# Cross-attention and a ternary feed-forward layer: another order of the first loads and of TensorE's first work

## What was changed

SyncE loads token tiles 0 and 1 ahead of the keys' weights and the first context, and tiles 2 and 3 ahead of the values' weights. TensorE turns tiles 0 and 1 ahead of the first keys, tile 2 between keys and values, and tile 3 between the second and the third piece of the first values. ScalarE's copies follow the same order. VectorE's program is the same.

```diff
+            load_x(0)
+            load_x(1)
             sp.dma_start(wk_sb[:, :, :], wk.rearrange("(c p) n -> p c n", p=P)).then_inc(wk_in, 16)
             load_ctx(0)
-            load_x(0)
+            load_x(2)
+            load_x(3)
             sp.dma_start(wv_sb[:, :, :], wv.rearrange("(c p) n -> p c n", p=P)).then_inc(wv_in, 16)
-            for t in range(1, 4):
-                load_x(t)
             sp.dma_start(wqo, wq.rearrange("(c p) n -> p c n", p=P)).then_inc(wq_in, 16)
...
+            copy_xt(0)
+            copy_xt(1)
             k_high(0)
+            copy_xt(2)
+            copy_xt(3)
             v_copy(0, V_BANK0)
-            for t in range(4):
-                copy_xt(t)
...
-            def values(b, to_bank=KV):
+            def values(b, to_bank=KV, chunks=range(NC)):
...
-                for k in range(NC):
+                for k in chunks:
                     for c in range(KD):
                         last = pe.matmul(bank[to_bank][0:KC, k * P:(k + 1) * P], ctx_sb[:, b % 2, c, k * KC:(k + 1) * KC],
                                          wv_sb[:, c, :], start=(c == 0), stop=(c == KD - 1))
-                last.then_inc(v_done, 1)
+                if chunks[-1] == NC - 1:
+                    last.then_inc(v_done, 1)
...
+            pe.wait_ge(id_in, 16)
+            turn_x(0)
+            turn_x(1)
             pe.wait_ge(wk_in, 16)
             keys(0)
+            turn_x(2)
             pe.wait_ge(wv_in, 16)
-            values(0, V_BANK0)
-            pe.wait_ge(id_in, 16)
-            for t in range(4):
-                turn_x(t)
+            values(0, V_BANK0, (0, 1))
+            turn_x(3)
+            values(0, V_BANK0, (2,))
             pe.wait_ge(wq_in, 16)
             pe.wait_ge(xt_copied, 4)
             for n in range(R):
```

## The computation

```
Q = LN(x) @ Wq / sqrt(32)          # 16 heads of 32
K = ctx @ Wk;  V = ctx @ Wv        # 4 groups, each for 4 heads
w = softmax(Q K^T + slope[h] * (key - query), masked)
x = x + (w V) @ Wo
gate, up = split(LN(x) @ ternary(w_gate_up)^T)     # 2048 each, bf16 groups of 64
h = silu(gate) * up
x = x + (h / rms(h)) @ ternary(w_proj)^T
```

## The kernel as it stood

| | |
|---|---|
| time, median of 3 runs | 385.93 us (385.48 to 387.06) |
| profiled execution | 387.24 us, span 385.3 us |
| TensorE (PE) busy | 368.4 us, 96% of the span |
| VectorE (DVE) busy | 297.1 us, 77% |
| ScalarE (ACT) busy | 173.1 us, 45% |
| GpSimd (POOL) busy | 29.1 us, 8% |
| chain that ended last | PE 63%, issue 16%, DVE 13%, DMA 3% |

### One profiled run, no edit

One profiled execution on the slowest core, in us unless ns is written; L12 is line 12 of the kernel. 1 busy time (PEld: TensorE's weight loads), 2 busy tenths in 40 slices (PEclk: granted clock), 3 DMA queues, 4 the chain that ended last, 5 costly groups with the idle time before them and its releaser, 6 DMA issues.

```text
span 385.3 us, 5485 instructions
## 1 busy us (share of the span) xinstructions
PE 368.4 (96%) x1962; PEld 185.4 (48%) x1962; DVE 297.1 (77%) x597; ACT 173.1 (45%) x312; POOL 29.1 (8%) x38
## 2 busy tenths in 40 slices
PE   6898999999999999998899999999999999899996
PEld 2656444646364646463244555556544444444342
DVE  1785778678797988857787889999968999999511
ACT  1313144565456546534366354467455554444100
POOL 4310000101010101010031000000000000100000
PEclk8999999999999999999999999999999999999999
DMA  8843980716767774040058000000000000000101
GB/s 242 296 141 78 188 213 25 165 49 167 166 173 152 180 152 112 23 113 2 1 74 145 2 1 0 2 1 0 3 0 2 0 0 2 2 27 29 54 29 54
DMA packets 27111, 29.52 MB, mean 77 GB/s; under 512 B 2566, under 2 KB 22182, under 8 KB 27084
## 3 DMA queue, kind: packets, MB, share of 16 engines
q1 hardware_dynamic: 22240, 22.58, 20.9%
q0 software_dynamic: 4176, 6.29, 9.6%
q10 hardware_dynamic: 668, 0.29, 0.3%
HBM read 23.42 MB, written 1.84 MB: 66 GB/s over the span
## 4 chain that ended last, share of the span: by engine, by line
PE 63%; issue 16%; DVE 13%; DMA 3%; ACT 2%; SPq 1%; POOL 0%; POOLq 0%; DVEq 0%
PE bank L1032 12%; PE bank L848 6%; PE bank L1075 6%; PE bank L926 5%; PE bank L864 5%; PE bank L885 5%; PE bank L900 5%; PE bank L907 5%; PE bank L826 4%; PE bank L813 4%; PE bank L887 4%; DVE wqo L743 3%; DVE ec_sb L749 2%; DMA x_sb<-x 2%; PE bank L915 2%
## 5 line engine op out<-in xcount | busy, mean ns | idle before, releaser
L1032 PE MATMUL bank<-q_part,w_sb 128*128 128x384 f16 (+1 forms) x512 | 99.8, 353 | 0.8 <-DVE w_sb L617 0.8
L558 DVE TENSOR_REDUCE row_max<-bank 128x1 f32<-128x375 f32 x112 | 57.7, 543 | 30.9 <-PE bank L864 30.1
L1032 PEld LDWEIGHTS bank<-q_part,w_sb 128*128 128x128 bf16 x512 | 50.0, 98 | 49.0 <-issue 1.3
L412 ACT ACTIVATE ec_sb<-bank 125x448 f32<-125x448 f32 x96 | 51.0, 545 | 36.7 <-PE bank L887 36.6
L425 ACT ACTIVATE w_scale<-bank 128x512 bf16<-128x512 f32 x48 | 26.3, 593 | 31.5 <-PE bank L915 31.5
L885 PE MATMUL bank<-kq_st 98*125 98x448 bf16 x96 | 35.1, 366 | 2.0 <-ACT ec_sb L412 1.1
L864 PE MATMUL bank<-kq_st 106*128 106x375 bf16 (+1 forms) x128 | 33.6, 329 | 1.9 <-DVE row_max L558 1.1
L887 PE MATMUL bank<-kq_st 106*125 106x448 bf16 x96 | 33.9, 353 | 0.0
L1075 PE MATMUL bank<-w_sb,ec_sb 128*128 128x512 bf16 x128 | 28.1, 379 | 0.6 <-DVE ec_sb L749 0.6
L471 ACT ACTIVATE q_part<-bank 128x384 f32<-128x384 f32 (+1 forms) x32 | 17.3, 542 | 24.4 <-PE bank L1032 24.3
L418 ACT ACTIVATE w2abs<-w_sb 128x1024 bf16<-128x1024 bf16 x24 | 25.2, 1048 | 4.4 <-DVE w_hat L603 4.4
(11 more groups left out here) (90 smaller groups left out, 478.5 us busy)
## 6 DMA issues: line engine op xcount, KB each, us to landing
ec_sb<-ctx_t SPq DMA_DIRECT2D x8, 750.0 KB, 4.8
kq_st<-q_part SPq DMA_DIRECT2D x48, 112.0 KB, 3.4
kq_st<-k_part SPq DMA_DIRECT2D x48, 93.8 KB, 3.3
w_sb<-w_gu POOLq DMA_DIRECT2D x4, 1024.0 KB, 10.3
w_sb<-w_proj POOLq DMA_DIRECT2D x1, 2048.0 KB, 15.7
x_sb<-x SPq DMA_DIRECT2D x7, 256.0 KB, 8.8
out<-wqo SPq DMA_DIRECT2D x7, 256.0 KB, 2.0
wqo<-wq SPq DMA_DIRECT2D x1, 1024.0 KB, 10.9
```

The costliest lines, as they stand in the source:

```text
L412: act.activation(e_v[:, c, g, :], bank[SC[u % 2]][0:KC, 0:RS], ACT.Exp).then_inc(exp_done, 1)
L558: dve.tensor_reduce(row_max[:, i:i + 1], bank[MX[i % 3]][:, 0:NKEY], AX_X, ALU.max).then_inc(mx_read, 1)
L1032: last = pe.matmul(bank[to][:, 0:width], w_gu_v[:, j // JM, c, col:col + P], x2t[:, half, c, first:first + width], start=(c == 0 and half ...
```

## A guess before measuring

The prediction took the waits up to the first query product as the bound: second turn at 11.9 us, then turns, slow keys and values to 21.3 against 18.10, 3.2 us later, all reaching the end: 389.1 us, range 387.3 to 390.5.

## Measured

Run time went up by 1.3%.

The changed kernel took 390.88 us (median of 4 runs, 390.51 to 391.71) against 385.80 us for the kernel before (4 runs), a ratio of 1.0129 with a 95% interval of 1.0100 to 1.0157: 1.3% slower. The profiled execution took 391.18 us with a span of 389.4 us; before it was 387.24 us with 385.3 us. So the traces differ by 4.1 us and the medians by 5.1; the interval reaches from 3.9 to 6.1 us (386 times 0.0100 and 0.0157). Busy time hardly moved: TensorE 368.3 us against 368.4, VectorE 297.3 against 297.1.

The account below looks back on a forecast made before the run.

Parts of the forecast that it names:

- The second turn needs tile 2, by VectorE's order: Start of the kernel: VectorE centres tile 1 after tile 2's statistics, so the second turn starts at about 11.9 us.
- Tile 2 lands at 9.5 to 11.2, likeliest 10.3, as fewer short rows lie ahead of it: Load queue, 1.8 MB deep: tile 2 takes tile 1's former place, whose statistics started at 11.14 us, but lands somewhat earlier.
- Keys run at the slow price after the wait: First keys on TensorE, after some 4 us empty: about 4.3 us at a half clock, against 2.69 later.
- The sum: first query product at 21.3 us, 3.2 us late: TensorE from the second turn: 11.9 + 0.9 + 4.3 + 0.66 + 2.8 + 0.66 + 0.1 = 21.3 us, against 18.10.
- All of the delay reaches the end: From the queries on, TensorE is nearly always busy, so all 3.2 us of delay reach the kernel's end.
- The time: the delay added to the median, 389.1 us, range 387.3 to 390.5: Whole kernel: 389.1 us with the query products 3.2 us later; chance 0.81 of slower by over 0.5%.
- The way to the other side: Start of the kernel: tile 2 by 8 us, clock up, keys 2.7 us, queries at about 17, giving 384.8 us.

## Afterwards

### Why the prediction was right in its mechanism and too small in its sum

The main cause, outright: the change puts the first two turns ahead of the first keys on TensorE, but VectorE's program, left as it was, centres tile 1 only behind the moments of tile 2, and tile 2's load now comes behind the keys' weights and context. Tile 2's moments started at 11.47 us, the second turn at 13.08, and keys at 13.99 instead of 7.37, at half the clock. The first query product came at 22.17 us instead of 18.10, and the time rose from 385.80 to 390.88 us. With VectorE's order alone changed, so that tile 1 is centred ahead of tile 2's moments, the query products started at 18.74 and the kernel took 387.94 us, 1.0017 times the kernel before (0.9982 to 1.0051), where the change as made had taken 1.0129 times. The two ratios have different runs of the kernel before under them (387.45 and 385.80 us); the changed kernels by themselves differ by 2.9 us, and their spans by 3.7 (389.4 and 385.7).

- *The second turn needs tile 2, by VectorE's order.* Right, and shown by that run: its second turn no longer waited for tile 2, the query products began 3.4 us earlier, and a tile 2 that was met at 12.06 hurt nothing. The trace agrees with what the Trainium skill says in "TensorE: Matmul & The Clock Gate", section "Architectural detail: the array is 16× 32×32, not 1× 128×128", that ScalarE's and VectorE's queues are strictly first in, first out: the centring of tile 1 needed nothing later than a power that was ready at 9.74 us, and started at 12.48.
- *Tile 2 lands at 9.5 to 11.2, likeliest 10.3, as fewer short rows lie ahead of it.* This step failed. It landed at 11.47, outside that range and 1.2 us after the likeliest time. The short rows of the values' weights were no longer ahead of it, but the rate of the DMA still dropped to 240 and 203 GB/s in the windows from 8 to 10 us, as it had before (213 and 193), and a second drop came with the new order of loads: from 4 to 6 us the DMA moved 227 GB/s where it had moved 364. The four kernels with the new loads have 195 to 284 GB/s there; the old loads under TensorE's new order have 346. The cause of both drops is open. The nearest row, tile 1 at the same depth of the queue at 11.14 us, was the better estimate without any correction.
- *Keys run at the slow price after the wait.* Right in kind: the granted clock was 0.50, the 1.2 GHz level, from 8 to 18 us; TensorE had been empty from 5.5 us when it fell. Sized at 4.3 us, keys took 4.79, as nearly all of them ran slow, while before the clock rose during them (0.64 granted from 10 to 11 us) and they took 4.42. The slow turn took 1.12 us, not 0.9. With four dummy products put in TensorE's empty stretches, which held the clock up, keys took 2.69 us and the kernel 388.35 us: from the second turn to the first query product it was 6.58 us instead of 9.09, so 2.5 us of the delay hang on the clock. The Trainium skill, "TensorE: Matmul & The Clock Gate", section "What's actually happening", has the two levels and that the idle state is the half one; the trace agrees, with 0.50 and 1.00 granted.
- *The sum: first query product at 21.3 us, 3.2 us late.* It was at 22.17, 4.07 late. Tile 2 gave 1.17 us too little, and the slow turn and keys, 5.70 us together in the chain of waits, 0.5 too little; the two later turns and values, 0.44 each and 2.62 there, were put 0.6 us too high at 0.66 each and 2.8, which gave about as much back. From keys to queries the tail did shorten, from 10.73 us (7.37 to 18.10) to 8.18 (13.99 to 22.17), because two turns and the waits for tiles 2 and 3 were out of it. That 2.55 us was the change's gain; the 6.62 us by which keys started later ate it: 6.62 less 2.55 is 4.07.
- *All of the delay reaches the end.* Right. In five kernels the first query product was 0.64, 1.13, 3.44, 4.07 and 4.74 us later than before (tile 1 centred first; dummy products; the new loads with TensorE's old order; the change; its TensorE order with the old loads), and the span grew by 0.4, 0.9, 3.4, 4.1 and 4.7 us. Nothing later absorbed it.
- *The time: the delay added to the median, 389.1 us, range 387.3 to 390.5.* This step failed too, and it is worth as much as the error in the delay. The start at 18.10 us was read from an execution that took 387.24 us, but the delay was added to a median of 385.93 us from other runs; that difference was put at nothing. The measured 390.88 is 1.8 us above 389.1: about 0.9 from the delay (4.07 us, not 3.2), and about 0.9 from this. With the right delay on the median the sum would have been 390.0, inside the range; on the profiled execution it is 391.3, and the changed kernel's profiled execution took 391.18.
- *What tells the kernel before's executions apart.* Its 25 runs beside the experiments spread from 385.64 to 390.46 us, and their time goes with the granted clock, taken as the mean of the whole execution: 12 runs at 0.999 to 1.000 took 385.64 to 387.25 us, 5 at 0.995 or 0.996 took 387.45 to 389.12, and 8 at 0.990 or 0.991 took 388.50 to 390.46. The profiled execution had 0.996; the changed kernel's four runs had 0.985 to 0.991. So the trace of before shows one in which the clock fell for some us at the start, and about half of its executions are without that. Whether the clock or a later landing of the first loads makes those longer is open, as no trace of the other two kinds was kept.
- *The way to the other side.* Named as tile 2 by 8 us and a clock that stays up. Tile 2 was never that early. What did bring the time close to before's was to take tile 2 out of the second turn's way.

The load order was the rival cause, and it is not free: the new loads with TensorE's old order took 390.24 us, 1.0066 times before (1.0030 to 1.0102), with the first query product at 21.54 us, since the context landed at about 10.1 us and keys waited 4.1 us for it with the clock falling. In the changed kernel that was hidden: the context landed 7.8 us after its issue at 2.12 us, about 4 us before keys started. The reverse, TensorE's new order with the old loads, took 1.0114 times (1.0048 to 1.0179). Each half alone loses, and the pair can pay only if the early turns really come early, as they did with tile 1 centred first: the turns ran from 8.67 us on, and keys waited 0.42 us for the context. Even then it was no faster than before: its ten runs took 387.03 to 388.94 us, all of them above the best of the kernel before, 385.64, and all with a mean granted clock of 0.990 to 0.996.

### What to carry to other kernels

When work is moved ahead on one engine, follow its inputs through the program order of every engine that makes them: here two reordered programs were held by a third that nobody touched, whose next instruction waited for a load of another tile. Put nothing that waits for a late load ahead of something whose operands come first, and look at what stands behind the wait: here a wait at the start was paid for again, in 2.5 us at half the clock. Where a load's landing decides the sum, take the row of the load at the same depth of the queue as it is (11.14 us), and allow for its spread: in four kernels with the new loads tile 2 was met at 11.04, 11.22, 11.47 and 12.06 us. And add a delay that was read from a trace to the time of that very execution; where its time is not the median's, the difference belongs into the range.

### What the runs showed that was not expected

- The DMA rate dropped to about 200 GB/s between 8 and 10 us in both kernels, whichever loads were then in the queue (213 and 193 GB/s before, 240 and 203 after), behind windows of 366 and 347; from 12 us on it was back at 380. With the new loads it dropped between 4 and 6 us as well, to 227 GB/s in the changed kernel, where it had been 364. The cause is open.
- The clock rose late after the long wait: keys started at 7.37 us before and the clock was on its way up in the window from 10 to 11; in the changed kernel they started at 13.99, behind a turn, and it was still at half in the window from 16 to 18.
- GpSimd held the first turn. VectorE had tile 0's and tile 1's variance by 5.9 us, but the powers stand in GpSimd's program behind the mask's conversion, which waited for the mask's loads; they ran from 8.56 to 9.74, and the first turn started at 9.85. In the changed kernel this cost nothing, as the second turn was later; with tile 1 centred early it was the wait of 3.5 us ahead of the turns. These are its rows in the timeline of the kernel after:

```profile
5.74 0.15 DVE L521 TENSOR_SCALAR rstd<-mv 128x1 f32<-128x1 f32 x1
...
7.41 1.17 POOL L308 TENSOR_SCALAR mask_less<-mask_sb 32x375 bf16<-32x375 uint8 x1 [3.63 <-DMA mask_sb<-mask]
8.56 1.18 POOL L314 TENSOR_TENSOR rstd<-rstd,half_pow 128x1 f32<-128x1 f32 x2
```
